# Six local-attention layers on one chip: the layer norm of the FFN input by products with constant matrices, a second bank for turning queries and keys, and another order of the stages

**Profiler page.** The page is one execution under the profiler, slowest core; times in us unless marked ns, Lnnn a source line. Parts: engine busy times, 40 slices in busy tenths (PEclk is TensorE's granted clock), DMA queues, the critical chain, the costliest instruction groups (busy, mean ns, idle before and its releaser), DMA issues.

```text
span 344.2 us, 10308 instructions; the slowest of 8 cores (339.7 to 344.2 us)
## 1 busy us (share of the span) xinstructions
PE 245.4 (71%) x4416; PEld 158.9 (46%) x4416; DVE 211.2 (61%) x440; ACT 182.5 (53%) x350; POOL 135.4 (39%) x108
## 2 busy tenths in 40 slices
PE   7257957588797784868777786886777867678455
PEld 3234521365562562625545254652645525455344
DVE  2788056745649859498685835749448387663712
ACT  2423625428358566475847537575366385735323
POOL 3430006522737926727270522734307526250000
PEclk9855587958789999999999869898698799978755
DMA  6991000000005220052201422005220002200000
GB/s 168 331 309 60 2 1 0 5 0 2 4 0 186 63 68 4 0 185 64 67 2 22 164 64 65 2 5 182 63 66 4 0 3 63 65 5 0 2 2 11
DMA packets 13948, 19.89 MB, mean 58 GB/s; under 512 B 1680, under 2 KB 10448, under 8 KB 13776
## 3 DMA queue, kind: packets, MB, share of 16 engines
q1 hardware_dynamic: 13904, 19.24, 18.1%
HBM read 19.14 MB, written 0.10 MB: 56 GB/s over the span
## 4 chain that ended last, share of the span: by engine, by line
PE 39%; DVE 25%; ACT 14%; issue 12%; POOL 6%; DMA 2%; SPq 0%; DVEq 0%; POOLq 0%; ACTq 0%
PE ps L671 10%; PE ps L758 8%; PE ps L687 6%; PE ps L744 5%; ACT qkT L943 4%; ACT L968 3%; DVE row_max L1187 3%; DVE raw L1189 3%; DVE xmax L1067 3%; ACT by_cos L956 2%; POOL by_cos L505 2%; DMA mask_u<-mask 2%; DVE raw L1212 2%; DVE raw L1206 2%; DVE row_sum L1198 2%
## 5 line engine op out<-in xcount | busy, mean ns | idle before, releaser
L505 POOL TENSOR_TENSOR by_cos<-raw,rot_cos 128x512 f32<-128x512 f32 x41 | 51.7, 1276 | 153.2 <-ACT raw L904 153.2
L671 PE MATMUL ps<-w_qkv,xs 128*32 128x512 f32 (+1 forms) x656 | 73.1, 567 | 23.1 <-issue 15.6
L514 POOL TENSOR_TENSOR by_sin<-by_sin,by_cos 128x512 f32<-128x512 f32 x41 | 51.5, 1275 | 8.6 <-DVE by_sin L1168 7.6
L943 ACT COPY qkT<-ps 128x512 f32<-128x512 f32 x41 | 23.9, 584 | 54.3 <-PE ps L687 54.1
L671 PEld LDWEIGHTS ps<-w_qkv,xs 128*32 128x32 f32 x656 | 19.3, 120 | 56.9 <-issue 43.4
L758 PE MATMUL ps<-by_cos,w_o 128*128 128x96 f32 (+2 forms) x208 | 36.8, 351 | 11.9 <-ACT by_cos L956 11.9
L758 PEld LDWEIGHTS ps<-by_cos,w_o 128*128 128x128 f32 x208 | 34.5, 259 | 13.8 <-issue 13.8
L687 PE MATMUL ps<-in_a,by_sin 128*128 128x128 f32 x164 | 29.5, 309 | 14.5 <-ACT qkT L943 8.9
L904 ACT COPY raw<-ps 128x512 f32<-128x512 f32 x41 | 23.8, 581 | 22.8 <-PE ps L671 22.7
L744 PE MATMUL ps<-raw,v_row 32*64 32x64 f32 (+1 forms) x1664 | 21.7, 236 | 18.1 <-DVE raw L1212 12.7
L1177 DVE TENSOR_TENSOR by_sin<-by_sin,ps 128x512 f32<-128x512 f32 x41 | 27.8, 682 | 10.9 <-ACT ps L933 7.0
(11 more groups left out here) (121 smaller groups left out, 375.2 us busy)
## 6 DMA issues: line engine op xcount, KB each, us to landing
w_qkv<-Wqkv SPq DMA_DIRECT2D x18, 512.0 KB, 5.7
w_o<-Wo SPq DMA_DIRECT2D x6, 512.0 KB, 4.2
in_c<-pack_c SPq DMA_DIRECT2D x1, 2048.0 KB, 12.8
w<-W SPq DMA_DIRECT2D x6, 341.0 KB, 2.9
w<-W SPq DMA_DIRECT2D x6, 192.0 KB, 3.2
in_w<-pack_w SPq DMA_DIRECT2D x1, 640.0 KB, 6.1
in_a<-pack_a SPq DMA_DIRECT2D x1, 320.0 KB, 3.3
in_b<-pack_b SPq DMA_DIRECT2D x1, 135.0 KB, 7.0
```

Source lines behind the costliest of these rows:

```text
L505: nc.gpsimd.tensor_tensor(by_cos[:, slot].rearrange("p (k h d) -> p k h d", k=2, d=HDIM), raw[:, slot].rearrange("p (k h d) -> p k h d", k ...
L514: nc.gpsimd.tensor_tensor(by_sin[:, slot], by_sin[:, slot], by_cos[:, slot], ALU.add).then_inc(rot_done.sem, 1)
L671: mm = nc.tensor.matmul(ps[WIN * q:WIN * q + WIN, FILL[n % 2], width * i:width * i + width], xs[:, WIN * slot:WIN * slot + WIN], weights[: ...
L943: nc.scalar.copy(qkT[:, slot + 1], ps[:, ATT[SET[at]][0], :].rearrange("p (b i) -> p b i", b=4))\
```

**Timings so far.**

| what | before |
|---|---|
| median of three runs | 346.6 us (345.11 to 349.51) |
| the profiled execution | 346.06 us, its span 344.2 us on the slowest core |
| busy TensorE (PE) | 245.4 us, 71% |
| busy VectorE (DVE) | 211.2 us, 61% |
| busy ScalarE (ACT) | 182.5 us, 53% |
| busy GpSimd (POOL) | 135.4 us, 39% |
| chain of waits: PE, DVE, ACT, issue, POOL | 39%, 25%, 14%, 12%, 6% |
| granted TensorE clock of the cores, mean | 0.827 to 0.849 |

**Computes.**

```python
def ffn_layer(x, g, bln, W1, b1, W2, b2):
    mu = x.mean(-1, keepdims=True)
    var = ((x - mu) ** 2).mean(-1, keepdims=True)
    xn = (x - mu) / jnp.sqrt(var + 1e-05) * g + bln
    hg = xn @ W1 + b1
    a, gate = jnp.split(hg, 2, -1)
    return a * jax.nn.gelu(gate, approximate=False) @ W2 + b2
...
def attn_layer(x, Wqkv, qs, ksc, Wo):
    qkv = x @ Wqkv
    q, k, v = ...            # 16 heads of 64
    q, k = l2norm(q) * qs, l2norm(k) * ksc
    q = q * cos * scale + rotate_half(q) * sin * scale
    k = k * cos * inv + rotate_half(k) * sin * inv
    out = local_attention(q, k, v)      # a window sees itself and the one before
    return out @ Wo
...
for i in range(DEPTH):                  # DEPTH = 6, x is B x 256 x 128
    x = attn_layer(shift_tokens(x), ...) + x
    x = ffn_layer(shift_tokens(x), ...) + x
```

**Modification.** The layer norm of the FFN input is done with the features left on partitions. A product with I - 1/128 (`less_mean`) centres x1, ScalarE squares, a product with 1/128 (`mean`) gives the variance on every partition, Ln and Exp run on 128 x n elements where they ran on n x 1, and VectorE multiplies. The turn of x1, `bn_stats`, `bn_aggr` and the turn back are gone. Every second slot of a group is turned in the shared bank 5 (`TURN`), so that a turn waits for the copy of the slot two before it; that bank is also used by the values, and `wait_users` orders the two. The rotation tables are built for the slots that a layer uses. The inactive `keep_warm` is dropped. `STARTS` and `WHEN` have new numbers throughout, with ten kinds of groups in place of five; (2, LAST), (3, MIDDLE), (3, LAST) and (4, MIDDLE) share the seventh.

```diff
--- before.py
+++ after.py
-KIND = {at: {(1, MIDDLE): 3, (2, MIDDLE): 4}.get(at, at[1]) for at in FILLED}
 SEQUENCE = sorted(FILLED)
+KIND = {at: n if n < 7 else max(6, n - 3) for n, at in enumerate(SEQUENCE)}
...
-STARTS = {(0, 0): 1.039, (0, 1): 6.933, (0, 2): 30.833, (1, 1): 50.329, (1, 2): 73.416, (2, 1): 95.685,
-          (2, 2): 119.502, (3, 1): 141.392, (3, 2): 165.459, (4, 1): 187.44, (4, 2): 211.527, (5, 1): 233.578,
-          (5, 2): 257.55}
+STARTS = {(0, 0): 0, (0, 1): 2.51, (0, 2): 6.42, (1, 1): 32.516, (1, 2): 62.695, (2, 1): 81.653, (2, 2): 101.087,
+          (3, 1): 118.56, (3, 2): 136.073, (4, 1): 153.587, (4, 2): 171.1, (5, 1): 188.613, (5, 2): 203.717}
 WHEN = {
...
-    "turn_x1": [[-0.653], [14.674], [15.028], [13.545], [14.546]],
-    "statistics": [[2.61], [15.972], [18.629], [15.054], [17.024]],
-    "deviation": [[3.344], [19.312], [19.188], [18.153], [19.227]],
-    "normalise": [[3.897], [17.524], [19.471], [17.009], [18.108]],
-    "turn_normed": [[3.301], [15.332], [19.119], [14.599], [15.647]],
...
+    "centre": [[23.57], [31.406], [48.64], [41.118], [28.615], [29.188], [27.298], [26.247], [34.934], [26.008]],
+    "square_x1": [[23.89], [32.146], [49.27], [41.737], [28.935], [29.508], [27.618], [26.567], [35.254], [26.588]],
+    "deviation": [[24.63], [33.516], [50.01], [42.988], [29.774], [31.058], [29.168], [27.317], [35.994], [27.328]],
+    "normalise": [[25.25], [34.136], [50.63], [43.608], [30.755], [31.678], [29.788], [27.937], [36.614], [27.948]],
+    "variance": [[24.26], [32.776], [49.64], [42.308], [29.305], [30.378], [28.488], [26.937], [35.624], [26.958]],
...
+    "fill": [[0, 0.9, 11.88], [0, 0.9, 2.97, 10.27, 11.17], [0, 8.71, 9.61, 15.812, 18.09],
+             [0, 3.02, 10.067, 10.967, 13.025, 15.524, 18.494, 22.744], [0, 0.9, 3.615, 6.73, 15.96],
+             [0, 0.9, 2.947, 5.446, 8.335, 17.036], [0, 0.9, 3.006, 5.505, 9.985], [0, 0.9, 3.016, 5.515, 11.235],
+             [0, 0.9, 4.945, 7.834, 9.674], [0, 0.9, 3.39, 4.29, 6.36]],
...
+    "turn_qk": [[8.49, 9.18], [11.62, 12.12, 14.42], [26.996, 27.696, 28.366],
+                [19.394, 19.924, 20.694, 21.304, 21.994], [9.819, 10.319, 11.63], [10.596, 11.226, 11.996, 12.906],
+                [8.544, 9.235, 10.475], [8.555, 9.245, 10.485], [12.804, 13.304, 14.204], [9.159, 9.849, 10.539]],
...
+    "scores": [[10.68], [16.282], [30.016], [23.794], [12.93], [14.846], [11.774], [11.784], [16.904], [11.839]],
...
+    "values": [[17.602], [25.177], [40.08], [35.018], [22.865], [23.369], [21.478], [20.918], [28.979], [20.789]],
...
+    "gate": [[26.19], [35.516], [51.87], [44.698], [33.085], [32.768], [30.878], [28.877], [37.554], [28.888]],
...
-KEEP_WARM = {
...
-        stat = sb("stat", [P, 2, 6])
-        mean_var = sb("mean_var", [P, 2, 2])
-        log_var = sb("log_var", [P, 2])
-        rstd = sb("rstd", [P, 2])
-        normed = sb("normed", [P, 2, DIM])
+        mean = sb("mean", [P, P])
+        less_mean = sb("less_mean", [P, P])
+        centred2 = sb("centred2", [P, 2, P])
+        log_var = sb("log_var", [P, 2, P])
+        rstd = sb("rstd", [P, 2, P])
+        normed = sb("normed", [P, 2, P])
         ffn_in = sb("ffn_in", [P, 2, P])
         gelu = sb("gelu", [P, 2, NCH, P])
...
-        DOWN, SCRATCH = SHARED
+        DOWN, TURN = SHARED
...
-        T_Y, T_X1, T_NORMED = 0, P, 2 * P
+        T_Y, T_X1, T_VAR = 0, P, 2 * P
...
+        def turn_bank(at, part):
+            return TURN if part % 2 else ATT[SET[at]][0]
...
+                    wait_layer(sp, gate_mm, layer - 1)
...
+            nc.gpsimd.memset(mean[:], 1.0 / DIM).then_inc(means_set, 1)
+            pool.wait_ge(a_loaded, 16)
+            pool.wait_ge(means_set, 1)
+            nc.gpsimd.tensor_tensor(less_mean[:], ident, mean[:], ALU.subtract).then_inc(means_set, 1)
...
             def table(layer, which):
+                first = FILLED[layer, MIDDLE][0] if layer else 0
                 lo, by = ((C_COS, C_SCALE), (C_SIN, C_SWAPPED))[which]
                 scale = in_c[:, by + QK * layer:by + QK * layer + QK].rearrange("p (o d) -> p o d", o=1)
-                nc.gpsimd.tensor_tensor((rot_cos, rot_sin)[which][:, layer % 2],
-                                        in_c[:, lo:lo + SLOTS * QK].rearrange("p (s d) -> p s d", d=QK),
-                                        scale.to_broadcast([P, SLOTS, QK]), ALU.mult).then_inc(pool_rot, 1)
+                nc.gpsimd.tensor_tensor((rot_cos, rot_sin)[which][:, layer % 2, first:],
+                                        in_c[:, lo + QK * first:lo + QK * SLOTS].rearrange("p (s d) -> p s d", d=QK),
+                                        scale.to_broadcast([P, SLOTS - first, QK]), ALU.mult).then_inc(pool_rot, 1)
...
-            def keep_warm(name, at, part=0):
-                if KEEP_WARM[name][KIND[at]][part]:
-                    earlier = [stage for stage in ORDER["values"] if stage < ORDER[name][PLACE[name][at, part]]]
+            def wait_users(bank, turn):
+                users = [("values", attT_out), ("down", x_ready) if bank == DOWN else ("turn_qk", qkT_out)]
+                for stage, read in users:
+                    earlier = [(at, part) for when, at, part in ORDER[stage]
+                               if (when, at, part) < turn and (stage != "turn_qk" or part % 2)]
                     if earlier:
-                        wait(pe, attT_out, earlier[-1][1])
-                    else:
-                        pe.wait_ge(x0_ready, 2 * TILES)
-                for _ in range(KEEP_WARM[name][KIND[at]][part]):
-                    nc.tensor.matmul(ps[:, SCRATCH, :], still[:, 0:P], still[:], start=True, stop=True)
+                        wait(pe, read, *earlier[-1])
...
             def turn_qk(at, part):
-                keep_warm("turn_qk", at, part)
                 slot = FILLED[at][part]
                 wait(pe, qk_done, at, part)
-                if part:
-                    wait(pe, qkT_out, at, part - 1)
-                elif BEFORE[at]:
+                if part >= 2:
+                    wait(pe, qkT_out, at, part - 2)
+                if part == 0 and BEFORE[at]:
                     wait(pe, hid_done, BEFORE[at])
+                if part % 2:
+                    wait_users(TURN, ORDER["turn_qk"][PLACE["turn_qk"][at, part]])
                 for b in range(4):
-                    mm = nc.tensor.transpose(ps[:, ATT[SET[at]][0], P * b:P * b + P], by_sin[:, slot, P * b:P * b + P], ident)
+                    mm = nc.tensor.transpose(ps[:, turn_bank(at, part), P * b:P * b + P], by_sin[:, slot, P * b:P * b + P], ident)
                 mm.then_inc(qkT_mm.sem, 1)
...
-                earlier = [stage for stage in ORDER["values"] if stage < ORDER["values"][PLACE["values"][at, 0]]]
-                if earlier:
-                    wait(pe, attT_out, earlier[-1][1])
-                earlier = [stage for stage in ORDER["down"] if stage < ORDER["values"][PLACE["values"][at, 0]]]
-                if earlier:
-                    wait(pe, x_ready, earlier[-1][1])
+                wait_users(DOWN, ORDER["values"][PLACE["values"][at, 0]])
+                wait_users(TURN, ORDER["values"][PLACE["values"][at, 0]])
...
-            def turn_x1(at, _):
+            def centre(at, _):
                 layer, g = at
                 lo, n = tokens(at)
-                keep_warm("turn_x1", at)
                 wait(pe, x1_done, at)
                 if ASKED.get((layer, g - 1)):
                     wait(pe, x1_done, (layer, g - 1))
                 if g == MIDDLE:
                     pe.wait_ge(carry_x1, min(layer + 1, 2))
-                nc.tensor.transpose(ps[0:n, ATT[SET[at]][0], T_X1:T_X1 + P], xs1[:, lo:lo + n], ident).then_inc(x1T_mm.sem, 1)
-            def turn_normed(at, _):
+                if at == SEQUENCE[0]:
+                    pe.wait_ge(means_set, 2)
+                nc.tensor.matmul(ps[:, ATT[SET[at]][0], T_X1:T_X1 + n], less_mean[:], xs1[:, lo:lo + n], start=True, stop=True)\
+                    .then_inc(x1c_mm.sem, 1)
+            def variance(at, _):
+                n = tokens(at)[1]
+                wait(pe, squared_x1, at)
+                nc.tensor.matmul(ps[:, ATT[SET[at]][0], T_VAR:T_VAR + n], mean[:], centred2[:, SET[at], 0:n], start=True, stop=True)\
+                    .then_inc(var_mm.sem, 1)
+            def gate_or_up(at, up):
                 lo, n = tokens(at)
-                keep_warm("turn_normed", at)
-                wait(pe, normed_done, at)
-                nc.tensor.transpose(ps[:, ATT[SET[at]][0], T_NORMED:T_NORMED + n], normed[0:n, SET[at], :], ident[0:n, 0:n])\
-                    .then_inc(nT_mm.sem, 1)
-            def gate_or_up(at, up):
-                lo, n = tokens(at)
-                keep_warm("up" if up else "gate", at)
                 wait(pe, ffnin_done, at)
...
             def down(at, _):
                 lo, n = tokens(at)
-                keep_warm("down", at)
-                place = PLACE["down"][at, 0]
```

(85 more changed lines are left out.)

31 lines of the change are left out of this document (16 added, 15 removed).

**Effect.** New time over old: 0.926, so faster.

The changed kernel takes 322.25 us in the median (318.09 to 324.16); beside it the kernel before took 345.87 us. The ratio is 0.926, with a 95% interval of 0.914 to 0.938: faster, by 7.4%. The profiled execution of the changed kernel took 324.16 us, a little above its median, and its slowest core has a span of 322.1 us. This run counts as a slow one, so the ratio leaves it out, and stages read from its profile may be up to 1% too long.

The account below looks back on a forecast made before the run. The prediction took the order of stages on in-order TensorE to bound the layers. Order 13 us, second bank 7 us and layer norm 3 us sum to a 23 us gain, giving 324 us, range 308 to 343 us.

Parts of the forecast that it names:

- the place of the bound: In the layers, stage order on in-order TensorE sets the time; TensorE idles a quarter of it, between 200 and 300 us.
- Order, 13 us: Projections in the layers: issuing them during the other group's softmax takes half of their 5.7 and 3.7 us waits, 13 us.
- Second bank, 7 us: Turns in the layers: a second bank removes each turn's wait for the copy before it, 2.5 us x 2.84, 7 us.
- Layer norm, 3 us: Layer norm: no turn back, a square for statistics, slightly dearer Ln and Exp; 0.2 us a group, 3 us over 13 groups.
- Smaller tables, nothing: Rotation tables on GpSimd: smaller ones save GpSimd time off the path, with no gain in the sum.
- The strongest way to the other side: 13 groups: TensorE stands for slower groups, shared bank couples turns with values; 0.6 us lost each, 354 us; slower by over 2%: 0.11.

**Why the prediction was right, and where its steps were not.**

The prediction was 324 us (308 to 343) and the time is 322.25 us. The direction, the size and the place of the bound held: TensorE, taking its stages in turn, was idle for a quarter of the layers behind badly placed stages. With the changed kernel its idle time fell from 94.8 to 74.0 us, the median over the cores, and its busy time by 1.9 us. The time was summed as three independent terms, 13 us for the order, 7 us for the second bank and 3 us for the layer norm. Their sum, 23 us, fits the 24 us measured, and that fit is luck: alone, the order costs 8 us and the bank gives 6.6. The terms do not add, and that is the step that failed.

The main cause of the gain is the new order of the stages together with the second PSUM bank for the turns. Neither does it alone. The new order alone (old norm, one bank, full tables) took 354.6 us, 8 us more than the kernel before; the second bank alone 340.4 us, 6.6 us less; the two together, with the smaller tables, 331.0 us. Had the two ratios multiplied (1.022 x 0.982 = 1.004), they would have cancelled; measured is 0.958, 16 us less. The reverse shows the same: the changed kernel with one bank took 347.5 us, so that the second bank is worth 25 us in it.

The traces say where. In layers 1 to 4, which take 173.6 us in the kernel before, the new order alone gives 7.1 us, the bank alone 5.8 us and the two together 18.6 us. Up to the end of layer 0 the new order costs 10.9 us with one bank and 2.8 us with two (old norm in both). Of TensorE's time, the order alone saves 1.7 us of idle, the bank alone 1.2 us, the two together 14.7 us. The loss with the order alone is in busy time: 6.3 us more for the same instructions, at a mean granted clock of 0.822 and not 0.840. The lower clock is no chance of one run: in the mean over the cores its four runs had 0.818 to 0.833, the 13 runs of the kernel before beside them 0.833 to 0.849. So the idle time shows that the two need each other, as its drop with both is far above the 3 to 8 us by which cores of one kernel differ; the clock adds to the difference, and why it was lower with that order and one bank is open.

Order, 13 us: taken as half of the projections' waits, behind other issue and for the new x. Over the whole span these fell from 23.0 to 17.9 us in the changed kernel, 5.1 us and not 13. More came from waits that were not in the sum: 11.9 us between the values and the output projection in the kernel before, 1.2 us after, because other work, mostly a projection of a later group, now stands there; and the waits of the values, 18.1 us before and 10.8 us after. With the bank and the old norm in both, the new order (and the tables) takes 331.0 us where the old takes 340.4 us, a gain of 9.4 us; with one bank it costs 8 us. The prediction did not ask what the new order puts on the path: in seven groups two turns in a row ahead of the layer norm's first product, in one of them five. In the changed kernel with one bank TensorE waited 18.1 us for the copies between turns, with two 1.0 us, and in these groups each wait holds both the layer norm of one group and the scores of the next.

Second bank, 7 us: taken from the trace of the old order (2.5 us of waits in 100 us, scaled to the layers), and near the time of the old order, where the bank alone measured 6.6 us, though not by its mechanism: 8.9 us of waits for copies went, 6.9 us came up at the turn back of the layer norm, and TensorE's idle time fell by 1.2 us only. It is the wrong number for the new order, as the number of turns that follow one another directly is set by the order. In the Trainium skill, "PSUM — Partial Sum Buffer", section "Summary: rules for kernel authors", reading PSUM while a matmul runs is to go to a different bank. This case agrees, and shows what it costs to have no second bank: TensorE waits 0.77 us, for a copy of 0.59 us, before the next turn of 0.63 us.

Layer norm, 3 us: measured 8.8 us (331.0 us with the old norm in the changed kernel, 322.25 us without), so this term was sized three times too small. The durations were about right. The old chain was two turns (0.39 and 0.35 us), statistics and their aggregation (0.29 and 0.18 us), Ln, Exp and the multiplication (0.30, 0.20 and 0.41 us), 2.1 us in all; the new one is two products (0.38 and 0.36 us), a square (0.25 us), Ln, Exp and the multiplication (0.35, 0.28 and 0.26 us), 1.9 us. The rest is position: the old norm has a turn on TensorE after the multiplication, which stands behind the other group's scores and makes the gate products wait 0.6 us for the FFN input in each of 12 groups, 7.0 us in all; the new norm's last TensorE step lies ahead of the scores, and 2.3 us of that wait is left. The turn back itself waited another 3.7 us for the multiplication; the variance product waits 1.7 us for the square. Together that is 6.7 us. The order turns the sign of this term: in the old order with the second bank the kernel takes 347.6 us with the new norm (and the smaller tables) and 340.4 us with the old one. There the variance product waits 7.2 us in all for its square, but TensorE's idle time is the same in both (94.1 and 93.6 us) and its busy time 7.4 us longer, so what makes the new norm a loss there is open.

Smaller tables, nothing: they were not tried alone. A table instruction on GpSimd took 2.39 us in the mean before and, where it got smaller, 1.82 to 2.09 us after. GpSimd was busy for 3.2 us less in all, and it has the least busy time of the four engines in both kernels. Their share in the 9.4 us of the order with the bank stays open.

The strongest way to the other side was told as the new order holding TensorE behind slower groups and the shared bank coupling turns with values, for 354 us. The new order with the old norm and one bank took just that, 354.6 us, but not in this way: TensorE was idle for 1.7 us less than in the kernel before, not more. The coupling did not show as a cost either: the second bank alone is faster.

Along the changed kernel, the eight groups of layers 1 to 4 gave 21.0 of the microseconds, and the last layer 3.9, where the two last groups overlap: their down products end 4.5 us apart, and 20.3 us apart before.

**What to carry to other kernels.**

Where several engines take stages in a fixed order, waits are no property of a stage but of what stands next to it: read a wait from the trace of the old order, and ask for each stage that a new order puts in a row whether its buffer lets two of them run back to back. Change order and buffers together, and test each with the other in place; alone, one may look harmful and the other worth a quarter of what it is. Read each trial along the kernel too, and split the engine's time into busy and idle: a part that looks harmful in the total can be a gain in most layers, and lose it again in one layer or to the clock. And place the steps of a long chain so that the ones on the busiest in-order engine come early, and the rest of the chain runs while that engine has a long stage of other work.

**What the runs showed of the hardware.**

The granted clock of TensorE differs from kernel to kernel, and not with the time alone. The die medians of the mean clock were 0.834 and 0.843 in the kernel before, 0.857 and 0.857 in the changed one, and 0.824 and 0.821 in the new order alone, whose slowest core had TensorE busy for 261.8 us, where the slowest core of the kernel before needed 245.4 us for the same instructions. A high clock does not make a fast kernel: the new norm, the second bank and the smaller tables put into the old order had 0.856 and 0.857 and took 353.3 us. The 16 products of an output projection took 2.00 us in a stretch at 1.00 and 3.62 us in one at 0.50, in the changed kernel. Its windows, the first two around these products:

```profile
268.80:270.80 2.00, 2.00 (x21) 1.91 (x24) 1.31 (x2) 1.22 (x2) 2.00 (x3) 1.00 0.00 0
305.70:309.10 3.40, 3.40 (x18) 3.40 (x18) 0.00 (x0) 2.91 (x5) 0.00 (x0) 0.50 0.00 0
...
294.00:297.00 3.00, 1.10 (x61) 1.02 (x60) 0.56 (x1) 1.28 (x3) 0.00 (x0) 1.00 0.03 5
297.00:300.00 3.00, 2.85 (x16) 2.61 (x14) 2.25 (x4) 0.00 (x0) 0.00 (x0) 0.55 0.00 0
300.00:309.00 9.00, 8.18 (x154) 7.70 (x155) 1.63 (x4) 5.50 (x10) 0.00 (x0) 0.50 0.01 2
```

These are the two levels, 2.4 and 1.2 GHz. On this core the clock fell after a stretch in which TensorE was busy for 1.10 of 3.00 us, and stayed at the lower level to the end, though TensorE was busy for 8.18 of the 9.00 us from 300 to 309 us. In the Trainium skill, "TensorE: Matmul & The Clock Gate", Part 1, the clock is said to have just these two levels and to be lowered by idleness; the fall agrees with it. What the stay at 0.50 through a busy stretch comes from, no run here shows.

A square of 128 x 96 out of PSUM by ScalarE took 0.251 us, less than the statistics of 96 x 128 by VectorE (0.290 us). A product of 128 x 96 in float32 with a constant matrix stands as two instructions in the trace and took 0.36 to 0.38 us, about as long as a turn.
